# A graph network's backward edge stage: eleven steps deep, in pair layout, merged within 256 edges

## The diff under test

The backward stage is rewritten. Lags now run from 0 to 11 (14 for the spill), with rings of four and eight buffers. Two rows lie interleaved in one tile ("pair layout"), so one statistics instruction serves two rows. Mean and root of the first norm come from the first stage, spilled with the rows. The equality matrix covers 256 edges instead of 512; counts come from VectorE with an accumulated sum instead of from TensorE, and gate logits from products and one reduction. The residual is a plain tensor sum, the last norm is ScalarE's, and VectorE adds the rows (`b_result`, `b_base`) that GpSimd added before. Index tables are made once at the start of the kernel and written to DRAM. Indirect adds wait for each other in pairs, in the last stage too.

```diff
+SOLO = Groups(1, 1)
+OCTO = Groups(1, 8)
 # sync, at the start
+                for i, index in enumerate((src_col, dst_col, next_col)):
+                    sp.dma_start(all_idx[:, i], index.rearrange("(g p) t -> p g t", p=P)).then_inc(idx_all, 16)
 # first stage
-                    held(sp, sp_passed, f_got[a.slot(U)], a.landed(0, 2 * T))
-                    sp.dma_start(spill(xd_dram, at_p), f_x[:, a.slot(2), T:]).then_inc(f_xd_out[a.slot(U)], 16)
+                    held(sp, sp_passed, f_xn_done, a.done())
+                    sp.dma_start(col_of(xd_dram, at_p), f_xs[:, a.slot(2), T * D:]).then_inc(f_xd_out[a.slot(U)], 16)
 # backward stage, gpsimd
-                walk(pool, EG, [(EACH, 2, b_result), (EACH, 2, b_filters), (EACH, 4, b_add), (EACH, 2, b_store),
-                                (EACH, 2, b_before)], (1, T))
+                            held(pool, pool_passed, b_added[2], a.landed(1))
+                            held(pool, pool_passed, b_added[3], a.landed(1))
+                        elif j == 2:
+                            held(pool, pool_passed, b_added[0], a.landed())
+                            held(pool, pool_passed, b_added[1], a.landed())
+                        added(pool, agg, b_agg_idx[:, k, j:j + 1], b_tot[:, k, j], AGG_ROWS - 1, True, b_added[j])
...
+                    pool.tensor_tensor(half_of(b_prod[:, s], 0), b_u[:, a.slot(U)], wb_h_b, ALU.mult).then_inc(b_uprod_done, 1)
+
+                walk(pool, EG, [(EACH, 0, b_products), (EACH, 11, b_store(2)), (EACH, 11, b_store(3)), (SOLO, 11, b_add(2)),
+                                (SOLO, 11, b_add(3)), (EACH, 10, b_store(0)), (EACH, 10, b_store(1)), (SOLO, 10, b_add(0)),
+                                (SOLO, 10, b_add(1))], (1, 5, T), ROUND, DEEP)
 # last stage, gpsimd
-                walk(pool, EG, [(EACH, 3, c_store), (EACH, 0, c_gather)], (1, 2, T))
+                walk(pool, EG, [(SOLO, 3, c_store(0)), (SOLO, 3, c_store(1)), (OCTO, 0, c_gather(0)), (OCTO, 0, c_gather(1)),
+                                (SOLO, 3, c_store(2)), (SOLO, 3, c_store(3)), (OCTO, 0, c_gather(2)), (OCTO, 0, c_gather(3))],
+                     (1, 2, T), ROUND)
 # backward stage, vector
+                    dve.tensor_tensor(half_of(b_prod[:, s], 1), tiles(B_HE), wb_he_b, ALU.mult).then_inc(b_prod_done, 1)
...
+                    dve.reduce_sum(b_arg[:, s], b_prod[:, s].rearrange("p (j h) d -> p j (h d)", h=2), axis=mybir.AxisListType.X)\
+                       .then_inc(b_arg_done, 1)
...
+                    for q in range(NP):
+                        last = dve.bn_stats(b_wbn[:, s, q * 6:(q + 1) * 6], b_w[:, a.slot(U), q * 2 * D:(q + 1) * 2 * D])
...
+                    dve.tensor_tensor(b_x1[:, k].rearrange("p (q d t) -> p q t d", q=NP, t=2),
+                                      b_yn.rearrange("p (q t) d -> p q t d", t=2),
+                                      rows_of(b_xs[:, a.slot(DEEP)]).rearrange("p (q t) d -> p q t d", t=2), ALU.add).then_inc(b_x1_done, 1)
...
+                    dve.tensor_tensor(b_out[:, k].rearrange("p (q t d) -> p q t d", q=NP, t=2),
+                                      b_x1[:, k].rearrange("p (q d t) -> p q t d", q=NP, t=2), c_b_two, ALU.add).then_inc(b_out_done, 1)
...
+                    dve.scalar_tensor_tensor(b_ssp[0:FF, :], bank[0:FF, B_F], 0.0, b_ln[:], ALU.max, ALU.add).then_inc(b_ssp_done, 1)
...
-                        last = dve.tensor_scalar(b_eq[:, s, j * R:(j + 1) * R], b_src[:, k], b_srcf[:, s, j:j + 1], None, ALU.is_equal)
+                        last = dve.tensor_scalar(b_eq[:, s, j], b_src[:, k, j // 2 * 2 * P:(j // 2 + 1) * 2 * P],
+                                                 b_rowsf[:, d, 0, j:j + 1], None, ALU.is_equal)
+                    for j in range(T):
+                        last = dve.scalar_tensor_tensor(b_junk[:, j], b_src[:, k, j // 2 * 2 * P:(j // 2 + 1) * 2 * P],
+                                                        b_rowsf[:, d, 0, j:j + 1], earlier[:, j % 2], ALU.is_equal, ALU.mult,
+                                                        accum_out=count[:, j:j + 1])
...
+                walk(dve, EG, [(EACH, 9, b_messages), (EACH, 0, b_back), (EACH, 7, b_shift_of_x1), (EACH, 2, b_gates),
+                               (EACH, 3, b_shift_of_w), (EACH, 10, b_base), (EACH, 5, b_residual), (EACH, 6, b_result),
+                               (EACH, 7, b_softplus), (EACH, 2, b_mixed), (SOLO, 9, b_sources_free), (EACH, 9, b_sources),
+                               (EACH, 1, b_dots), (EACH, 5, b_shift_of_y)], (1, T, 3, 5), ROUND, DEEP)
 # backward stage, scalar
+                        last = act.activation(b_yn[:, j], one_of(b_y, j), ACT.Identity, bias=b_ynm[:, s, j:j + 1],
+                                              scale=b_rstdy[:, s, j:j + 1])
...
+                walk(act, EG, [(EACH, 4, b_transposed), (SOLO, 11, b_totals_free), (EACH, 11, b_totals), (EACH, 7, b_roots_of_x1),
+                               (EACH, 7, b_softplus), (EACH, 3, b_roots_of_w), (EACH, 2, b_exps), (EACH, 6, b_last_norm),
+                               (EACH, 0, b_hidden_rows), (EACH, 2, b_part_of_he), (EACH, 8, b_filters), (EACH, 7, b_x1_normed),
+                               (EACH, 8, b_x1_transposed), (EACH, 3, b_normed), (EACH, 4, b_hidden), (EACH, 5, b_roots_of_y)],
+                               (1, T), ROUND, DEEP)
 # backward stage, tensor
+                    pe.matmul(bank[:, B_W, 0:T * FF], ones_row[:], b_in_row[:].rearrange("p j f -> p (j f)"), start=True, stop=False)
...
+                        for j in (i - i % 2, i - i % 2 + 1):
+                            last = pe.matmul(tots[:, i], b_eq[:, s, j, at:at + P], b_xij[:, s, j], start=(j % 2 == 0), stop=(j % 2 == 1))
...
+                walk(pe, EG, [(EACH, 3, b_up), (EACH, 7, b_filters), (EACH, 7, b_x1_transposes), (EACH, 9, b_totals),
+                              (EACH, 5, b_filters_hidden), (EACH, 2, b_transposes), (EACH, 0, b_aggregates), (EACH, 7, b_products),
+                              (EACH, 3, b_down)], (1, 5), ROUND, DEEP)
```

More of the change, by code:

```diff
@@ L1057, in build @@
[L1057 to L1068, removed]
@@ new lines, in build @@
+        b_flag, b_jump = (fsb("b_" + n, [P, T]) for n in ("flag", "jump"))
+        b_arg = fsb("b_arg", [P, 2, T])
+        b_wbn, b_ybn, b_zbn = (fsb("b_" + n, [P, 2, NP * 6]) for n in ("wbn", "ybn", "zbn"))
+        (b_ex, b_exp1, b_beta, b_nbeta, b_lnw, b_rstdw, b_wnm, b_lny, b_rstdy, b_lnz, b_rstdz, b_znm) = (
+            fsb("b_" + n, [P, 2, T]) for n in "ex exp1 beta nbeta lnw rstdw wnm lny rstdy lnz rstdz znm".split())
+        b_yn = fsb("b_yn", [P, T, D])
+        b_ynm = fsb("b_ynm", [P, 2, T])
@@ new lines, in one_of, with half_of, rows_of, mean_of_rows @@
+        def one_of(tile, j):
+            return tile.rearrange("p (q d t) -> p q d t", q=NP, t=2)[:, j // 2, :, j % 2]
+        def half_of(prod, h):
+            return prod.rearrange("p (j h) d -> p j h d", h=2)[:, :, h]
+        def rows_of(xs):
+            return xs[:, 0:T * D].rearrange("p (j d) -> p j d", j=T)
+        def mean_of_rows(xs):
+            return xs[:, T * D + T:T * D + 2 * T]
+        def rstd_of_rows(xs):
+            return xs[:, T * D + 3 * T:T * D + 4 * T]
+        c_idx = fsb("c_idx", [P, DEEP, T], I32)
@@ L1198, in _, with added, b_store, step @@
-                walk(pool, EG, [(EACH, 3, c_store), (EACH, 0, c_gather)], (1, 2, T))
+                def added(pool, dram, index, rows, last_row, strict, signal):
+                    pool.indirect_dma_start(dram, bass.IndirectOffsetOnAxis(ap=index, axis=0), rows, None,
+                                            bounds_check=last_row, oob_is_err=strict, compute_op=ALU.add).then_inc(signal, 16)
+                def b_store(j):
+                    def step(a):
+                        k = a.slot(U)
+                        if j == 0:
+                            held(pool, pool_passed, b_out_done, a.done())
+                            held(pool, pool_passed, b_loaded2[k], a.landed(0, 5))
+                        scatter(pool, out, b_put_idx[:, a.slot(DEEP), j:j + 1], b_out[:, k, j * D:(j + 1) * D], N - 1, b_put[k])
+                    return step
@@ new lines, in _, with c_gather, step @@
+                all_of(pool, b_put, EG, T)
+                for landed in b_added:
+                    pool.wait_ge(landed, 16 * EG)
+                def c_gather(j):
+                    def step(a):
+                        k, d = a.slot(U), a.slot(DEEP)
+                        if j == 0:
+                            held(pool, pool_passed, c_ready[d], a.landed(0, 2))
+                            held(pool, pool_passed, c_tr_done, a.done(U))
+                            held(pool, pool_passed, c_share_done, a.done(U))
+                        gather(pool, c_agg[:, k, j], agg, c_idx[:, d, j:j + 1], N - 1, c_got[k])
+                    return step
@@ L1213, in b_back @@
                     dve.tensor_tensor_scan(b_g[:, s, ::-1], b_next[:, ::-1], b_q[:, k, ::-1],
```

(131 more changed lines are left out.)

456 lines of the change are left out of this document (211 added, 245 removed).

## The computation

```python
h = relu(layernorm(x))
k, q, v = h @ Wk, h @ Wq, edge_attr_128 @ Wv          # per head
logits = (k[src] * q[dst]).sum(-1) / sqrt(16) + edge_weight * W_dis
att = segment_softmax(logits, dst)
he = segment_sum(v * att, dst)                        # N rows, most of them zero
beta = sigmoid(concat([he, h, he - h]) @ W_beta)
he = beta * h + (1 - beta) * he
out = relu(layernorm(he, g, b) @ W_ff1) @ W_ff2
x = x + layernorm(out + he)
h = relu(layernorm(x)) @ w_in + b_in
W = (ssp(edge_attr_32 @ w_f1 + b_f1) @ w_f2 + b_f2) * edge_weight
agg = segment_sum(h[dst] * W, src)                    # ssp(v) = softplus(v) - log 2
return x + ssp(agg @ w_o1 + b_o1) @ w_o2 + b_o2
```

## Baseline

| what | value |
|---|---|
| median of three executions | 3615.03 us |
| profiled execution, its own time | 3618.89 us |
| its span in the profile | 3617.2 us |
| busy PE / DVE / ACT / POOL | 2715.4 / 2610.5 / 2254.4 / 2462.2 us |
| first edge of the backward stage (first load) | 1702.3 us |
| last stage, L1194 POOL x196: busy, idle before | 307.9, 66.5 us |
| last stage, L460 POOL `room<-agg` x196: busy, idle before | 202.0, 62.1 us |

### Profiler output for the unedited kernel

One profiled execution on the slowest core, in us unless ns is written; L12 is line 12 of the kernel. 1 busy time (PEld: TensorE's weight loads), 2 busy tenths in 40 slices (PEclk: granted clock), 3 DMA queues, 4 the chain that ended last, 5 costly groups with the idle time before them and its releaser, 6 DMA issues. The chain is left out here.

```text
span 3617.2 us, 51265 instructions
## 1 busy us (share of the span) xinstructions
PE 2715.4 (75%) x11378; PEld 1837.9 (51%) x11378; DVE 2610.5 (72%) x8401; ACT 2254.4 (62%) x5884; POOL 2462.2 (68%) x1831
## 2 busy tenths in 40 slices
PE   4788888888888888886788888888888864444443
PEld 3455545555555455553567677676766752222221
DVE  6999999999999999996787777777777731111111
ACT  4898889889889889885555555555555522222221
POOL 4777777677677667672366666666666677888887
PEclk9999999989889899897666566665666655555555
DMA  6633332333333333322132222222222212222222
GB/s 221 246 111 112 97 115 97 99 110 97 105 103 103 105 97 110 100 98 87 42 66 65 51 65 53 65 65 51 65 54 63 53 17 30 31 31 32 31 31 30
DMA packets 236178, 289.79 MB, mean 80 GB/s; under 512 B 119633, under 2 KB 146056, under 8 KB 235958
## 3 DMA queue, kind: packets, MB, share of 16 engines
q1 hardware_dynamic: 147078, 198.64, 17.5%
q0 software_dynamic: 81536, 62.76, 11.6%
q10 hardware_dynamic: 7344, 26.36, 1.8%
HBM read 153.61 MB, written 135.74 MB: 80 GB/s over the span
## 5 line engine op out<-in xcount | busy, mean ns | idle before, releaser
L1002 PEld LDWEIGHTS bank<-w_c,room 128*128 128x128 f32 x3136 | 452.6, 229 | 187.2 <-issue 111.7
L460 POOL DMA_INDIRECT room<-in_x_dram,room x392 | 461.9, 1178 | 104.9 <-issue 97.1
L1002 PE MATMUL bank<-w_c,room 128*128 128x128 f32 x3136 | 490.1, 321 | 55.6 <-ACT room L895 30.5
L575 POOL TENSOR_TENSOR room<-room 128x1024 f32<-128x1024 f32 x98 | 232.2, 2369 | 261.4 <-ACT room L913 260.1
L989 PE MATMUL bank<-room,w_c 128*128 128x512 f32 x784 | 390.9, 622 | 0.0
L913 ACT ACTIVATE room<-room 128x128 f32<-128x128 f32 x784 | 328.7, 491 | 96.1 <-DVE room L783 96.0
L1194 POOL DMA_INDIRECT out_dram<-room x196 | 307.9, 1571 | 66.5 <-issue 58.9
L1172 POOL DMA_INDIRECT agg<-room x196 | 311.1, 1587 | 60.5 <-issue 54.8
L1560 PE MATMUL bank<-room 128*128 128x64 f32 (+1 forms) x1568 | 348.1, 395 | 0.0
L559 POOL TENSOR_TENSOR room<-room,wb_row 128x1024 f32<-128x1024 f32 x98 | 229.0, 2337 | 153.7 <-DVE room L701 152.7
L1560 PEld LDWEIGHTS bank<-room 128*128 128x128 f32 x1568 | 323.7, 304 | 0.0
(11 more groups left out here) (205 smaller groups left out, 6975.4 us busy)
## 6 DMA issues: line engine op xcount, KB each, us to landing
room<-in_x_pairs_dram SPq DMA_DIRECT2D x98, 512.0 KB, 4.4
out_dram<-room SPq DMA_DIRECT2D x98, 512.0 KB, 2.7
agg<-zeros ACTq DMA_DIRECT2D x50, 512.0 KB
room<-in_dst_row_dram SPq DMA_DIRECT2D x49, 256.5 KB
room<-in_attrT_dram SPq DMA_DIRECT2D x49, 256.0 KB
xd_dram<-room SPq DMA_DIRECT2D x49, 256.0 KB, 3.0
q_dram<-room SPq DMA_DIRECT2D x49, 256.0 KB, 4.7
room<-q_dram SPq DMA_DIRECT2D x49, 256.0 KB
```

The source lines that it names most:

```text
L460: pool.indirect_dma_start(to, None, dram, bass.IndirectOffsetOnAxis(ap=index, axis=0), bounds_check=last_row, oob_is_err=False).then_inc(s ...
L575: pool.tensor_tensor(d_out[:, k], d_out[:, k], d_xc[:, k].rearrange("p (j d) -> p j d", j=TD), ALU.add)\
L1002: last = pe.matmul(tiles(D_O)[:, j], d_rz[:, e * H2 + h, j * P:(j + 1) * P], w2_c[:, h], start=(h == 0), stop=(h == H2 - 1))
```

## A guess before measuring

The prediction took DVE to bind the backward stage, 92% full at 18.2 us per group. From 3615 us it took 300 for that stage and added 20 for the table loads: 3335 us, range 3265 to 3430.

## Measured

New time over old: 0.9041, so faster.

The kernel went from 3616.3 us to 3270.65 us (median of four, 3262.51 to 3274.77); the ratio is 0.9041, 95% interval 0.9018 to 0.9064. The profiled execution took 3262.51 us, its span is 3260.8 us against 3617.2.

What follows compares the result with a forecast made beforehand.

Steps and rivals of the forecast that it cites:

- The step that no engine fills the time and that the rest is waiting from engine to engine: Backward stage before the change: 25.0 us per group, PE busy 21.6, DVE 19.1, POOL 15.9, ACT 13.5; only four ticks deep.
- The step that DVE binds, filled as in the first stage to 92%: Backward stage after the change: DVE sets the period, 92% full as in the forward stage, giving 18.2 us per group.
- The step that DVE needs 16.7 us a group: Backward stage: DVE loses ten of 16 statistics and other work, gains sums, a reduction and counts; estimated 16.7 us per group.
- the forecast had three quarters of the comparisons gone: Backward stage, part of DVE's 16.7 us estimate: DVE loses three quarters of its comparisons.
- The step of 49 groups at 18.2 us and 80 us to fill and drain: Backward stage: 49 groups make 892 us, filling and draining eleven ticks adds about 80, against some 1273 us before.
- The step that PE needs some 15 us at a clock of 0.62: Backward stage: PE loses half the merge products, gate and count products, gains one bias product; some 15 us per group.
- POOL was put near 14.5 us: Backward stage: POOL keeps eight indirect transfers and one product per group, near 14.5 us.
- The step that the tables at the start cost 20 us: Start: three table loads of 18,816 pieces of 16 bytes, about 10 us at 8 ns over 16 engines; 20 allowed.
- The step that the last stage doesn't change: Last stage: POOL issues indirect transfers back to back; two gathers cover the 3.3 us waits between pairs of adds; no change.
- the 300 of the forecast: Backward stage: 300 us were to go from the some 1273 us it lasted before.

## Review

### Why the prediction was right, and where it was not

The kernel gained 9.6%, from 3616.3 to 3270.65 us. Forecast were 3335 us with a range of 3265 to 3430, so the direction held, and the range held by 6 us at its lower edge. The main cause is depth: lags of up to eleven ticks let four engines work at once on a stage that had been a chain of waits. With the new pieces put back to lags of 0 to 5 ticks, in about the order of the kernel before, and the instructions left as they are, the kernel took 3852.35 us, 582 us more than with lags of 0 to 11 and 233 us more than the kernel before. From DVE's first comparison to the first gather of the last stage the time was 1268 us before, 1433 us with the new pieces at the old depth, and 846 us at eleven. So the rewritten pieces alone, in the order tried, make the stage 164 us longer, although PE, DVE and POOL have less to do. More steps from one engine to another are a likely reason, which no run tested. Whether another order at that depth is faster, and what the old pieces do at eleven ticks, wasn't tried, so how much of the gain the new pieces add to the depth stays open.

- The step that no engine fills the time and that the rest is waiting from engine to engine: right. The best-filled engine went from 86% (PE) to 93% (DVE) of a period that fell from 25.0 to 15.4 us.
- The step that DVE binds, filled as in the first stage to 92%: the share came out at 92.6%, but what binds was missed in the main. Doing a DVE product of 0.69 us twice in each group cost 4 us by the medians, not 34. Leaving out 2.6 us of POOL's transfers a group gained 7 us, within the spread. Leaving out PE's bias product, 1.12 us a group, gained 39 us and left DVE 96% busy. As the trace reads, the stage is held by a chain through PE and ACT, while DVE stands still for 7% of the time and POOL, its 0.3 us between transfers counted as work, for 6%. Whether the 39 us came from PE's time, from the length of the step from transposed row to message, or from the granted clock (0.78 without the bias product, 0.75 with it) wasn't separated. And part of the 92.6% seems not to be DVE's own work: its residual sum took 1181 ns in the mean of 400 us in mid-stage, but some 0.7 us in the groups where POOL's product didn't run beside it, and the difference is 12 of DVE's 370 busy us.
- The step that DVE needs 16.7 us a group: mis-sized, and the largest error of the sum. Measured are 14.2. The durations of DVE's instructions after the change add up to 16.8 us a group, but DVE is busy for only 14.2 of them, as the end of an instruction lies over the start of the next (the statistics row: two of 419 ns stand in the timeline as 0.75 us). I had added up whole durations for the new list, against a busy time for the old one. The Trainium skill (Perfetto Trace Analysis, Optimizing Scalar/DVE Operations) says of the fixed overhead of such an instruction that the profiled latency is about twice the engine-busy time, because the acknowledgement of the write overlaps the next instruction; the trace agrees in kind, with 2.6 us of 16.8 over some 41 records a group. One part of the list was misread the other way: the forecast had three quarters of the comparisons gone. A group has four before and after, now over half the elements, and they are busy 1.8 us a group before (36 groups from 1750 to 2650 us) and 1.3 after (26 groups from 1950 to 2350 us):

```profile
L1288 DVE TENSOR_SCALAR room<-room 128x512 f32<-128x512 int32 x144 | 64.3, 509 | 0.3 <-issue 0.3
...
L1405 DVE TENSOR_SCALAR room<-room 128x256 f32<-128x256 int32 x104 | 32.8, 375 | 0.0
```

- The step of 49 groups at 18.2 us and 80 us to fill and drain: 49 at 15.4 us are 754 us, and 97 us were left for both ends, 47 of them POOL alone working off its indirect transfers. The stage took 851.5 us instead of 972.
- The step that PE needs some 15 us at a clock of 0.62: it took 13.8, at 0.74. POOL was put near 14.5 us: it was busy 12.2, and 14.5 with the time between its transfers. Four more transposes a group (0.97 us at the clock of the changed kernel) cost nothing, with the clock at 0.78.
- The step that the tables at the start cost 20 us: they cost 31. DVE starts 8.6 us later, and ACT was held until 55.8 us: the issue of the write of the second table took 15.9 us of its queue, and four zero stores behind it 11.7, where such four took 3.0 in the kernel before. The sum had the three loads, at 8 ns for each of 18,816 pieces, and that was near: from 11 to 26 us the queue of the loads moved 19,043 packets in 74.5% of the time of 16 engines, some 9 ns each. It had nothing for writing the finished tables back, which is 12,544 small pieces in two writes. From 27.7 to 55.9 us the queue that carried them moved 12,731 packets in 85.6% of the time of the 16 engines, some 30 ns each. Both figures for one packet are estimates from these traces. With the writes issued by SyncE at its first spill, five ticks into the stage, ACT's first work was at 33.0 us, but only 14 us were gained. The Trainium skill (Perfetto Trace Analysis, What "DMA-bound" means) names both the DMA engines themselves and the sequencer of the issuing engine as things that can bind; here ScalarE's queue issued from 28.2 to 55.8 us without a pause while the 16 engines were busy for nearly all of that time too, and the two weren't separated. The first stage grew by another 16 us, spread over ticks 30 to 98; no run was made for that.
- The step that the last stage doesn't change: missed, by 20.6 us. The order by pairs exposes no landing in the steady state, but POOL now changes between adds and gathers four times a group instead of twice, and the first two after a change take longer. In the kernel before, four adds in a row took 1.62, 1.57, 1.55 and 1.54 us and four gathers 1.07, 1.05, 1.00 and 1.00; now every add is a first or a second. A group takes 13.1 us instead of 12.85, which makes 12 us in all. At the end, with no gathers left, each pair of adds waits for the one before: five waits of some 2.6 us instead of two, 8 us more.

The timeline of POOL in the last stage of the changed kernel, the first half of a group up to its first gather:

```profile
2802.58 1.62 POOL L1206 DMA_INDIRECT out_dram<-room  x1 [0.30 <-issue]
2804.50 1.57 POOL L1206 DMA_INDIRECT out_dram<-room  x1 [0.30 <-issue]
2806.38 1.08 POOL L478 DMA_INDIRECT room<-agg,room  x1 [0.30 <-issue]
```

The second gather takes 1.04 us, and the next pair of adds starts at 2809.12 us. And at its end:

```profile
3229.35 1.55 POOL L1206 DMA_INDIRECT out_dram<-room  x1 [2.62 <-DMA out_dram<-room]
3231.20 1.69 POOL L1206 DMA_INDIRECT out_dram<-room  x1 [0.30 <-issue]
3235.62 1.55 POOL L1206 DMA_INDIRECT out_dram<-room  x1 [2.73 <-DMA out_dram<-room]
```

The errors of +27 us at the start and in the first stage and +21 us in the last partly cancel the 124 us that the backward stage gained beyond the 300 of the forecast; that is why the total lies within the range. With the error of the backward stage alone the time would have been some 3211 us (3335 less 124), outside the range, so that the range held is in part luck.

### What to carry to other kernels

Where no engine is over 90% busy and each waits once a group for the next, put more groups in flight first, and judge the rewrite of the pieces at that depth: here the same pieces cost 164 us at lags of up to five and gained 422 us at eleven. Estimate the new period from busy time, not from the sum of durations. Several engines were nearly full at once here, and relieving one of them gave little for POOL and 39 us of 3271 for PE. Transfers of thousands of tiny pieces held the issuing queue and filled the DMA engines, so count the writes as well as the loads, and look at what else stands behind them.

### What the runs showed of the hardware

- Among three runs PE's granted clock was higher where PE had more to do: 0.59 with the new pieces at the old depth, where PE was busy 68% of the time; 0.75 in the changed kernel, busy 449 of 500 us; 0.78 with four transposes more a group, busy 444 of 500 us with 115 matmuls more. The added work cost no time that the runs show. This is one profile of each kernel, and the order doesn't hold throughout: the kernel before stood at 0.62 with PE busy 86% of the time, and the kernel without the bias product at 0.78 with PE busy 418 of 500 us, so load alone doesn't set it.
- The residual sum of DVE, 128x512 (L1365), took 0.67 to 0.73 us in 28 of the 49 groups of the changed kernel and 0.92 to 2.55 us in the other 21. Each of those 21 overlaps in time with POOL's product of 128x512 (L1239), and the four of 2.53 to 2.55 us, the one at 2145.65 us among them, overlap the whole of it. POOL's product took 1.26 to 1.84 us. With the same instructions at the old depth the two never overlapped, and all 49 sums took 0.67 to 0.69 us and all 49 products 1.26 to 1.27 us. The timing suggests that the two lengthened each other where they ran together; no run moved the product alone, so this isn't shown by an experiment:

```profile
2145.65 2.55 DVE L1365 TENSOR_TENSOR room<-room 128x512 f32<-128x512 f32 x1
...
2145.81 1.83 POOL L1239 TENSOR_TENSOR room<-room,wb_row 128x512 f32<-128x512 f32 x1
```
